# Attention's start and the first expert layer: keys on ScalarE, pair sums and a norm's root on GpSimd, queries finished in PSUM, route rows turned two experts later

## The chip, the cores and the metric

The kernel runs on all 8 cores of one Trainium2 chip. The eight cores work on four sequences, two cores to a sequence, and exchange nothing. The metric is the device time of the slowest core in microseconds (us), the median of the runs.

## The reference, cut to what matters

A macaron block over x of shape (4, 1024, 128): half a mixture-of-experts layer, causal attention, and half a mixture-of-experts layer again, each on a layer norm of x.

```python
x = x + 0.5 * ffn(layernorm(x))     # 8 experts of 128x512, top 2 of them, each token weighted by its gates
x = x + attn(layernorm(x))          # 16 heads of 8, scores * rel_emb[min(|i-j|, 16)], causal, softmax
x = x + 0.5 * ffn(layernorm(x))

q, k, v = xn @ Wq, xn @ Wk, xn @ Wv
scores = einsum('bhqd,bhkd->bhqk', q, k) * a_k      # a_k from rel_emb and the distance
attn = softmax(where(causal, -inf, scores) / sqrt(hd))
out = (attn @ v) @ Wo + bo
```

## The kernel before, in words

Engines: PE is TensorE, DVE is VectorE, ACT is ScalarE, POOL is GpSimd, SP issues DMAs. The names are as in the profile. Every engine has one instruction queue, run strictly in order; the order is written out by hand in Python loops, and engines meet through counting semaphores (`wait_ge`). A core holds 1024 tokens of one sequence as 8 tiles of 128; it owns four of them (the queries it must answer), and computes keys and values for all. Values that need more than bf16 are held as a bf16 high part and a bf16 low part, and a product is three bf16 matmuls.

**First expert layer** (`ffn_pe`, `ffn_act`, `ffn_dve` with n = 1, about 13 to 76 us). The first 512 tokens go densely through all 8 experts. Step e of PE's loop issues up(e) (12 matmuls 512 wide into banks 0 to 3), at one step `route_rows` (4 small matmuls, L573, that turn the gate weights into rows, bank 7), down(e-1) (48 matmuls 128 wide, L660 to L663), `pe_fold(e+2)` (8 float32 matmuls, L426, that fold W_out into an expert's second matrix; bank `fold_bank`: 6 for odd experts and 7 for even ones from the third on), from step 6 on `pe_group(e-6)` (L1179: turns gathered rows; banks 6, 7) and, one step after `route_rows`, `bias_sum` (L586, bank 6). `wait_bank(pe, b)` waits for the last reader of bank b: for a fold that is the DVE's `dve_fold` (L438), for a group `dve_group_lo` (L1196). For each expert ACT writes two relu copies of each of four parts (L770, L773), and DVE subtracts them (L885); ACT's next expert waits part by part for the DVE's subtraction of the one before, as there is one float32 buffer. Between these DVE works through `dve_sort` (about 50 small instructions), which also makes the gate weights for `route_rows`. POOL makes low parts of weights (L411) and scatters rows by 8 indirect DMAs (L1153); when these have landed SP loads the rows into `slots` in groups (L2015).

**Blocks** (`blocks_pe` and others, 76 to 110 us): 15 blocks of 128 gathered rows for the second 512 tokens, PE nearly always busy. POOL sends each block's rows to DRAM; when all are there SP loads them as `pairs` (L2019), two rows for each token. Between the blocks the first half of the keys and queries is projected.

**Attention** (110 to about 220 us). 16 stages (g, s): four heads of group g, the owned query tile s; first all with s = 0, 1, then all with s = 2, 3. `HALVES` lists two heads of a stage each time (two banks), with P's inserted: PE's B makes the scores, DVE's R reads them for the row maximum and writes the band next to the diagonal scaled (L1901, L1903), DVE's M takes the maximum of the stage (L1913), POOL's M splits it (L1834 to L1838, not for s = 0) and adds it to the band (L1841), PE's MP and ACT's MA put it into the queries for s > 0. The units S (PE, scores turned), exp (ACT, L1793) and PV (PE, L1764) follow one or two stages behind. `attention_events` writes one list of events, and every engine runs its own part of it in this order. At step k stand: B of half k, units, [I], [V], R of half k-1, [ID], [K], [LA], M. Extra events:
- K at steps 2 and 9: DVE's `attn_dve_keys(0, 2)` and `(0, 3)` copy a group's keys four times, masked for each head (4 instructions, L1483).
- LA at steps 4 to 8, DVE: `pairs_and_norm`: two sums (L1860) that finish the second half of x, then its layer norm: bn_stats (L328), bn_aggr, var_eps, a guess for the root, Newton steps (L344 to L352), xn (L355). After it I (PE transposes, step 10), ID (DVE's low part).
- P, at steps 14 and 15 (groups 0 and 1) and 22 and 23 (groups 2 and 3), PE: keys and queries of the second half for a group, nine matmuls (L1434 to L1436); ACT's bf16 copy (L1446) and DVE's low rows into `Kfull` (L1465) and `queries` (L1455). The half two behind uses the same banks and waits for `pr_done`.
- O: output projection of a block of stages; CS and ND its copy and normalisation (ACT L1807, DVE L1869 to L1875).

**Second expert layer** (220 to 270 us): only owned tokens; POOL's `pool_root` makes the root of its second norm (L364 to L370, 12 instructions).

## Time and profile before

| | |
|---|---|
| median of 3 runs | 272.5 us (271.82 to 285.44) |
| profiled execution | 273.38 us, its slowest core (core 7) spans 271.6 us |
| spans of the cores | 267.0 to 271.6 us, mean granted TensorE clock 0.949 to 0.974 |
| PE busy | 241.2 us, 89% of the span |
| DVE busy | 218.7 us, 81% |
| ACT busy | 171.6 us, 63% |
| POOL busy | 106.7 us, 39% |

Times on the trace are microseconds from the span's start on core 7. The profile's chain of work that ended last gives PE 66% of the span and DVE 23%. A busy share says little by itself here: DVE is full in some stretches and PE in others. In timeline rows the columns are start, duration, engine, line, operation, output<-inputs, shape, count, and in brackets the idle time before it with what ended it; ACT and PE overlap successive instructions a little, so that a sum goes by starts and not by durations.

### The profile page before, as it was taken

To read this page: it belongs to the slowest core of one execution; us is meant where nothing else is said; L and a number is where in the kernel's file an instruction comes from. 1 tells how busy PE (TensorE), PEld (TensorE's weight loads), DVE (VectorE), ACT (ScalarE), POOL (GpSimd) and SP (SyncE) were. 2 spreads that over 40 slices of the span, in tenths; PEclk is the share of its full clock that TensorE was granted. 3 is DMA by queue.
4 is the path that set the end of the run, shared out by engine and by line. 5 is a ranking of instruction groups with operands and counts; after the bars stand their busy time and mean duration, and the time that the engine had idled before them with its cause. 6 is when DMAs were issued, how large, how long until landed. Compare 5 with 4: busy or idle time off the path is not lost.

```text
span 271.6 us, 7655 instructions; the slowest of 8 cores (267.0 to 271.6 us)
## 1 busy us (share of the span) xinstructions
PE 241.2 (89%) x2993; PEld 191.2 (70%) x2993; DVE 218.7 (81%) x623; ACT 171.6 (63%) x331; POOL 106.7 (39%) x132
## 2 busy tenths in 40 slices
PE   8799947999997989569697998599999999999995
PEld 4577717777797978447476665366777768989995
DVE  4949795489998786799979879957778947988975
ACT  1587972599935567313465383246676879979981
POOL 6013078459524543337372581566643300500000
PEclk9999995999999999957999999869999999999999
DMA  5678631160000101200000000000000000000000
GB/s 142 172 224 251 186 116 39 52 137 2 4 4 29 33 30 33 77 30 2 0 2 2 1 2 0 2 0 2 4 2 4 2 0 2 2 0 5 22 0 22
DMA packets 7045, 11.14 MB, mean 41 GB/s; under 512 B 826, under 2 KB 4794, under 8 KB 7010
## 3 DMA queue, kind: packets, MB, share of 16 engines
q1 hardware_dynamic: 6242, 9.08, 12.2%
q0 software_dynamic: 768, 1.58, 1.7%
q8 instruction: 24, 0.39, 0.6%
q14 instruction: 11, 0.09, 0.1%
HBM read 7.81 MB, written 2.84 MB: 39 GB/s over the span
## 4 chain that ended last, share of the span: by engine, by line
PE 66%; DVE 23%; ACT 3%; issue 3%; DMA 2%; SPq 1%; another core or an unknown queue 1%; DVEq 0%; ACTq 0%
PE PS L1764 7%; PE PS L660 5%; PE PS L662 5%; PE PS L663 5%; PE PS L622 4%; PE PS L624 4%; PE PS L623 4%; PE PS L1747 4%; DVE shared L1903 4%; PE PS L1744 4%; PE PS L1708 3%; PE PS L426 2%; DVE stage_km L1483 2%; DMA par<-p 2%; DVE mid_lo L885 2%
## 5 line engine op out<-in xcount | busy, mean ns | idle before, releaser
L1793 ACT ACTIVATE PT<-PS 128x512 f32<-128x512 f32 x80 | 45.1, 596 | 41.3 <-PE PS L1744 23.4
L770 ACT ACTIVATE shared<-PS,par 128x256 f32<-128x256 f32 (+1 forms) x96 | 50.4, 562 | 7.1 <-PE PS L624 4.2
L885 DVE TENSOR_TENSOR mid_lo<-shared,mid_hi 128x512 bf16<-128x512 f32 (+1 forms) x64 | 47.5, 756 | 7.7 <-ACT mid_hi L777 3.0
L660 PE MATMUL PS<-weights,mid_hi 128*128 128x128 bf16 x248 | 45.1, 225 | 0.2
L662 PE MATMUL PS<-weights,mid_hi 128*128 128x128 bf16 x248 | 45.2, 225 | 0.0
L663 PE MATMUL PS<-weights,mid_lo 128*128 128x128 bf16 x248 | 45.1, 225 | 0.0
L622 PE MATMUL PS<-t_hi,weights 128*128 128x256 bf16 (+1 forms) x92 | 28.1, 305 | 1.0 <-ACT shared L770 0.7
L624 PE MATMUL PS<-t_hi,weights 128*128 128x256 bf16 (+1 forms) x92 | 28.1, 305 | 0.0
L623 PE MATMUL PS<-t_lo,weights 128*128 128x256 bf16 (+1 forms) x92 | 28.1, 305 | 0.0
L1764 PE MATMUL PS<-PT,vaug 128*32 128x128 f32 x640 | 27.0, 289 | 0.0
L660 PEld LDWEIGHTS PS<-weights,mid_hi 128*128 128x128 bf16 x248 | 25.0, 101 | 1.7 <-issue 0.7
L662 PEld LDWEIGHTS PS<-weights,mid_hi 128*128 128x128 bf16 x248 | 25.1, 101 | 0.8
L663 PEld LDWEIGHTS PS<-weights,mid_lo 128*128 128x128 bf16 x248 | 25.1, 101 | 0.0
L1705 PE MATMUL PS<-neg_bf,ident_bf 128*128 128x128 bf16 x64 | 14.1, 233 | 12.1 <-DVE mxp L1903 5.7
L773 ACT ACTIVATE mid_hi<-PS,par 128x512 bf16<-128x512 f32 x32 | 24.2, 755 | 0.0
L1841 POOL TENSOR_TENSOR shared<-shared,nmr 128x1024 f32<-128x1024 f32 x12 | 22.7, 1892 | 0.9
L1284 POOL DMA_INDIRECT pairs_d<-shared x15 | 14.8, 990 | 20.5 <-ACT shared L1264 19.3
L905 DVE SCALAR_TENSOR_TENSOR X<-PS,route,X 128x128 f32<-128x128 f32 x62 | 18.0, 342 | 3.8 <-issue 3.5
L411 POOL TENSOR_TENSOR weights<-stage_km,weights 128x512 bf16<-128x512 f32 x7 | 8.4, 1222 | 32.0 <-ACT weights L401 23.3
L1895 DVE TENSOR_REDUCE mxp<-PS 128x2 f32<-128x1024 f32 x16 | 19.4, 1221 | 1.8 <-PE PS L1708 1.3
L1708 PE MATMUL PS<-stage_km,queries 128*128 128x256 bf16 (+1 forms) x64 | 19.7, 352 | 1.1 <-DVE mxp L1903 1.1
L1903 DVE CUSTOM_DVE_ANT_0 shared<-PS,c 128x256 f32<-128x256 f32 x48 | 18.3, 418 | 1.7 <-PE PS L1711 1.7
(292 smaller groups left out, 666.6 us busy)
## 6 DMA issues: line engine op xcount, KB each, us to landing
stage_km<-w SPq DMA_DIRECT2D x6, 512.0 KB, 5.2
stage_km<-w SPq DMA_DIRECT2D x4, 256.0 KB, 4.9
slots_d<-shared SPq DMA_DIRECT2D x1, 975.0 KB, 6.8
par<-p SPq DMA_DIRECT2D x1, 904.5 KB, 6.0
shared<-slots_d SPq DMA_DIRECT2D x3, 260.0 KB, 3.7
X<-x SPq DMA_DIRECT2D x2, 256.0 KB, 3.2
h<-pairs_d SPq DMA_DIRECT2D x2, 256.0 KB, 3.1
pairs_d<-shared POOLq DMA_INDIRECT x15
```

What stands on the lines that cost most here:

```text
L622: pe.matmul(bank[ht][:, 0:width], w_h, t_hi[:, cols], start=True, stop=False)
L623: pe.matmul(bank[ht][:, 0:width], w_h, t_lo[:, cols], start=False, stop=False)
L624: pe.matmul(bank[ht][:, 0:width], w_l, t_hi[:, cols], start=False, stop=True).then_inc(f["up_full"], 1)
L660: pe.matmul(o, m_h, w2_hi[:, e, ht, :], start=(ht == 0 and t == 0), stop=False, skip_group_check=True)
L662: pe.matmul(o, m_h, w2_lo[:, e, ht, :], start=False, stop=False, skip_group_check=True)
L663: ins = pe.matmul(o, m_l, w2_hi[:, e, ht, :], start=False, stop=(ht == HT - 1), skip_group_check=True)
L770: act.activation(units_of(n, c, q, ht, ht + 1)[:, 0, :], bank[ht][:, 0:width], ACT.Relu, bias=b1[:, HT * e + ht:HT * e + ht + 1]).then_inc ...
L885: dve.tensor_tensor(lo, units, hi, ALU.subtract).then_inc(f["lo_dve"], 1)
L1708: ins = pe.matmul(bank[j][:, 0:far], QF[:, g, qs], KM[:, g, j, k0:k1_], start=not band, stop=True, skip_group_check=True)
L1764: ins = pe.matmul(bank[6][32 * j:32 * (j + 1), o], vaug[:, kt, 4 * g + j, :], PT[:, i % RING, j, :], start=(kt == 0), stop=(kt == 2 * s + ...
L1793: act.activation(PT[:, i % RING, :, :], bank[4 + i % 2].rearrange("p (j q) -> p j q", j=4), ACT.Exp).then_inc(a["exp_done"], 1)
L1903: ins = dve.tensor_tensor_reduce(out=T[:, r, j, :], in0=bank[j][:, far:far + BAND], in1=a_[:], scale=1.0, scalar=LOWEST, op0=ALU.mult, op1 ...
```

## The change

Five things, and what goes with them:
- **Route rows.** `ROUTE_AT` for the first expert layer goes from 3 to 5. `route_rows` is issued after up(5) and not after up(3); `bias_sum`, ACT's `route_copy` and DVE's `add_bias` are one step behind and go from step 4 to step 6, where `pe_group(0)` stands ahead of `bias_sum`.
- **Keys on ScalarE.** The masked key copies of groups 2 and 3 (first half) are 8 ACTIVATEs, at steps 1 and 6, and no longer 8 DVE instructions at steps 2 and 9.
- **Pair sums and root on GpSimd.** POOL does the two sums after its work for stage 1 and the 12 instructions of the norm's root after its work for stage 2. DVE does the statistics at step 6 (after R(5), ahead of M of stage 2), the guess at step 7 and, when the root is there, xn at step 9. I and ID go one step later.
- **Second half's queries finished in place.** ACT copies PE's product with the bias (`q_hi`), PE adds the low rows into the same bank by one more matmul with a diagonal matrix (`low_rows`), and ACT writes `queries` from PSUM (event L). DVE has no part in it. The banks are free for the halves two behind at `q_done`.
- **Values' bank.** The first half's values use bank 5 and not 3, and half 1 doesn't wait for them.

```diff
+        low_rows, their_query_hi = sb("low_rows", [P, P], BF16), mid_lo[:, 0, :, :]
...
-                dve.wait_ge(s_root, 1)
+                dve.wait_ge(s_root, root_by_pool)
...
-        def pool_root(pool, n, c):
-
-            ts = tiles_of(n, c)
-            pool.wait_ge(s_guess, 1)
+        def pool_root(pool, ts, turn):
+
+            done = turn - 1
+            pool.wait_ge(s_guess, turn)
...
-        ROUTE_AT = {(1, 0): 3, (1, 1): 1, (2, 0): 1, (2, 1): 4}
+        ROUTE_AT = {(1, 0): 5, (1, 1): 1, (2, 0): 1, (2, 1): 4}
...
+                act.activation(low_rows[:], ident, ACT.Identity, scale=c1[:, K1["qlo"]])
...
-        PROJECTIONS = [(c, g, query) for c in range(2) for g in range(GROUPS) for query in (False, True)]
+        PROJECTIONS = [(0, g, query) for g in range(GROUPS) for query in (False, True)]
+        PROJECTIONS += [(1, g, False) for g in range(GROUPS)]
...
+        def pe_products(pe, c, g, query, b):
+
+            x_hi, x_lo = (t[:, CHUNK * c:CHUNK * (c + 1)] for t in (t_hi, t_lo))
+            if query:
+                x_hi, x_lo = (t.rearrange("p (s two k) -> p s two k", two=2, k=P)[:, :, 1, :] for t in (x_hi, x_lo))
+            half = CHUNK // 2
+            for w, o in ((0, bank[b][:, 0:half]), (1, bank[b][:, half:CHUNK])) if query else ((2, bank[b]),):
+                pe.matmul(o, wa_hi[:, w, g, :], x_hi, start=(w != 1), stop=False, skip_group_check=query)
+                pe.matmul(o, wa_lo[:, w, g, :], x_hi, start=False, stop=False, skip_group_check=query)
+                ins = pe.matmul(o, wa_hi[:, w, g, :], x_lo, start=False, stop=True, skip_group_check=query)
+            return ins
+
+        def query_bank(g):
+            return 2 * (g % 2) + 1
+
+        def attn_pe_their_query(pe, g):
+            pe_products(pe, 1, g, True, query_bank(g)).then_inc(a["q_full"], 1)
+
+        def attn_act_their_query_hi(act, g):
+            act.wait_ge(a["q_full"], g + 1)
+            act.activation(their_query_hi[:, g, :], bank[query_bank(g)], ACT.Identity,
+                           bias=c1[:, K1["qbias"]]).then_inc(a["q_hi"], 1)
+
+        def attn_pe_their_query_low(pe, g):
+            pe.wait_ge(a["q_hi"], g + 1)
+            pe.matmul(bank[query_bank(g)], low_rows[:], their_query_hi[:, g, :], start=False, stop=True,
+                      skip_group_check=True).then_inc(a["q_low"], 1)
+
+        def attn_act_their_query(act, g):
+            act.wait_ge(a["q_low"], g + 1)
+            half = CHUNK // 2
+            act.activation(queries[:, :, g, half:CHUNK], bank[query_bank(g)].rearrange("p (w n) -> p w n", w=2),
+                           ACT.Identity).then_inc(a["q_done"], 1)
...
-            if (c, g) == (0, 2):
-                dve.wait_ge(s_bdn, BLOCKS)
-            dve.wait_ge(a["pr_done"], PER_CHUNK * c + 2 * g + 1)
+            dve.wait_ge(a["pr_done"], PER_CHUNK + g + 1 if c else 2 * g + 1)
             for j in range(4):
                 ins = dve.tensor_scalar(key_place(c, g, j), Kfull[c][:, g, :], head_of(j), None, ALU.mult)
             ins.then_inc(a["k_dve"], 1)
 
+        def attn_act_keys(act, g):
+
+            act.wait_ge(s_bdn, BLOCKS)
+            act.wait_ge(a["pr_done"], 2 * g + 1)
+            for j in range(4):
+                ins = act.activation(key_place(0, g, j), Kfull[0][:, g, :], ACT.Identity, scale=head_of(j))
+            ins.then_inc(a["k_act"], 1)
...
-            return (3, 7)[r]
+            return (5, 7)[r]
...
-        KEYS_AT, NORM_AT, NORM_STEPS, INPUT_AT_STEP, VALUES_AT = {2: 2, 9: 3}, range(4, 9), 4, 10, 15
+        KEYS_AT, NORM_AT, INPUT_AT_STEP, VALUES_AT = {1: 2, 6: 3}, {6: 3, 7: 1, 9: None}, 11, 15
...
+                if 1 <= k < len(HALVES) and HALVES[k - 1][0] is None:
+                    ev.append(("L", HALVES[k - 1][1]))
...
                     if before is None:
-                        pe.wait_ge(a["pr_done"], PER_CHUNK + 2 * g + 2)
+                        pe.wait_ge(a["pr_done"], PER_CHUNK + g + 1)
+                        pe.wait_ge(a["q_done"], g + 1)
...
-                for query in (0, 1):
-                    attn_pe_project(pe, PER_CHUNK + 2 * n + query)
+                attn_pe_project(pe, PER_CHUNK + n)
+                attn_pe_their_query(pe, n)
+            elif kind == "L":
+                attn_pe_their_query_low(pe, i)
...
-                if i == 1:
-                    wait_bank(pe, value_bank(0))
...
+                attn_act_project(act, PER_CHUNK + HALVES[i][1])
+                attn_act_their_query_hi(act, HALVES[i][1])
+            elif kind == "L":
+                attn_act_their_query(act, i)
+            elif kind == "K":
+                attn_act_keys(act, i)
...
+                if i == 1:
+                    pool.wait_ge(s_pairs, 32)
+                    theirs = X[:, THEIRS, :]
+                    for k in range(2):
+                        pool.tensor_tensor(theirs, theirs, pairs[:, k, :, :], ALU.add).then_inc(a["added"], 1)
+                        pool.wait_ge(a["added"], k + 1)
+                if i == 2:
+                    pool_root(pool, slice(TPC, 2 * TPC), 1)
...
-            dve.wait_ge(s_pairs, 32)
-            theirs = X[:, THEIRS, :]
-            for k in range(2):
-                yield from gap(dve, dve.tensor_tensor(theirs, theirs, pairs[:, k, :, :], ALU.add))
-            yield from dve_layer_norm(dve, TPC, TPC, a["xn_ready"])
-
-        late_norm = pairs_and_norm(nc.vector)
+        def norm_of_pairs(dve):
+
+            dve.wait_ge(a["added"], 2)
+            yield from dve_layer_norm(dve, TPC, TPC, a["xn_ready"], root_by_pool=1)
...
-                for query in (0, 1):
-                    attn_dve_project(dve, PER_CHUNK + 2 * g + query)
+                attn_dve_project(dve, PER_CHUNK + g)
...
-            elif kind == "K":
-                attn_dve_keys(dve, 0, i)
             elif kind == "LA":
-                if i:
+                if i is None:
                     finish(late_norm)
                 else:
-                    advance(late_norm, NORM_STEPS)
+                    advance(late_norm, i)
```

## Rows read from the trace of the kernel before

**Rows 1.** PE's waits by total, 10 to 110 us: total us, times, longest.
```profile
PE PS L573 <- DVE weights L438: 5.5, 1, 5.5
```
**Rows 2.** Windows: busy us (count) of PE, PEld, DVE, ACT, POOL; clock; DMA share; GB/s.
```profile
36.50:42.00 5.50, 0.18 (x1) 0.00 (x0) 5.43 (x16) 3.53 (x6) 4.24 (x4) 0.90 0.05 16
42.00:48.00 6.00, 5.82 (x54) 5.66 (x55) 2.45 (x6) 0.15 (x1) 5.11 (x4) 0.52 0.10 33
...
160.00:170.00 10.00, 8.33 (x105) 5.62 (x104) 9.83 (x23) 4.83 (x10) 2.96 (x6) 1.00 0.01 2
...
174.00:180.00 6.00, 5.47 (x53) 3.10 (x51) 4.89 (x17) 2.39 (x4) 2.90 (x5) 0.50 0.00 0
```
**Rows 3.** DVE's timeline, 28 to 56 us.
```profile
39.72 0.68 DVE L885 TENSOR_TENSOR mid_lo<-shared,mid_hi 128x512 bf16<-128x512 f32 x1
...
41.36 0.68 DVE L438 SCALAR_TENSOR_TENSOR weights<-PS,weights 128x512 bf16<-128x512 f32 x1
41.95 2.48 DVE L885 TENSOR_TENSOR mid_lo<-shared,mid_hi 128x512 bf16<-128x512 f32 x4
```
**Rows 4.** PE's timeline, first expert layer: fold of expert 5, group 0.
```profile
47.78 1.11 PE L426 MATMUL PS<-par,stage_km 128*128 128x128 f32 x8
...
67.30 0.61 PE L1179 MATMUL PS<-c,shared 128*128 128x128 f32 x4
```
**Rows 5.** ACT's timeline, 28 to 82 us.
```profile
49.91 0.60 ACT L433 ACTIVATE weights<-PS 128x512 bf16<-128x512 f32 x1 [7.76 <-PE PS L426]
...
57.81 0.73 ACT L770 ACTIVATE shared<-PS,par 128x512 f32<-128x512 f32 x1
...
58.95 0.75 ACT L770 ACTIVATE shared<-PS,par 128x512 f32<-128x512 f32 x1
```
**Rows 6.** SP's timeline: the load of the gathered rows.
```profile
52.77 2.03 SPq L2015 DMA_DIRECT2D shared<-slots_d  x4
```
**Rows 7.** DVE's timeline, 56 to 82 us.
```profile
59.73 4.70 DVE L885 TENSOR_TENSOR mid_lo<-shared,mid_hi 128x512 bf16<-128x512 f32 x4
...
69.52 0.75 DVE L1196 SCALAR_TENSOR_TENSOR h<-PS,par,h 128x512 bf16<-128x512 f32 x1
```
**Rows 8.** DVE's groups by shape, 111.5 to 141 us: busy us, mean ns, idle.
```profile
L1483 DVE TENSOR_SCALAR stage_km<-Kfull,c 128x512 bf16<-128x512 bf16 x12 | 5.1, 491 | 0.0
```
**Rows 9.** DVE's timeline in attention.
```profile
119.15 1.42 DVE L1860 TENSOR_TENSOR X<-X,h 128x512 f32<-128x512 f32 x2
...
122.94 1.83 DVE L344 TENSOR_TENSOR newton<-rstd 128x4 f32<-128x4 f32 x1
...
140.74 0.16 DVE L1913 TENSOR_REDUCE nmax<-mxp 128x4 f32<-128x4 f32 x1
...
158.06 0.74 DVE L1455 SCALAR_TENSOR_TENSOR queries<-pr_hi,c,PS 128x512 bf16<-128x512 bf16 x1
...
161.14 2.52 DVE L1895 TENSOR_REDUCE mxp<-PS 128x2 f32<-128x1024 f32 x2
```
**Rows 10.** POOL's timeline in attention: band sums of stages 0 and 2, a bias sum.
```profile
116.75 1.89 POOL L1841 TENSOR_TENSOR shared<-shared,nmax 128x1024 f32<-128x1024 f32 x1 [5.03 <-DVE nmax L1913]
...
126.48 1.89 POOL L1841 TENSOR_TENSOR shared<-shared,nmax 128x1024 f32<-128x1024 f32 x1 [1.73 <-DVE nmax L1913]
128.33 0.73 POOL L1848 TENSOR_TENSOR X<-X,par 128x256 f32<-128x256 f32 x1
```
**Rows 11.** POOL's timeline: first and last of `pool_root`'s 12 instructions.
```profile
230.85 0.30 POOL L364 TENSOR_TENSOR newton<-rstd 128x2 f32<-128x2 f32 x1 [17.80 <-DVE rstd L334]
...
235.34 0.20 POOL L370 TENSOR_TENSOR rstd<-rstd,newton 128x2 f32<-128x2 f32 x1
```
**Rows 12.** ACT's timeline: the two projection copies of group 3.
```profile
159.09 1.34 ACT L1446 ACTIVATE pr_hi<-PS,c 128x512 bf16<-128x512 f32 x2 [0.59 <-PE PS L1436]
```
**Rows 13.** PE's timeline: P of group 0; half 25's first matmuls.
```profile
140.54 0.38 PE L1434 MATMUL PS<-t_hi,wa_hi 128*128 128x512 bf16 x1
...
161.78 0.60 PE L1708 MATMUL PS<-stage_km,queries 128*128 128x512 bf16 x2
```

More of the change, by code:

```diff
@@ L274, in build @@
             "xn_ready", "tr_full", "hi_ready", "lo_ready", "x_biased", "pr_full", "pr_hi", "pr_done", "k_ready",
-            "k_dve", "v_full", "v_ready", "nmax_ready", "m_chain", "m4_ready", "nm_ready", "mt_full", "mt_done", "td_ready", "s_full",
+            "k_dve", "k_act", "q_full", "q_hi", "q_low", "q_done", "v_full", "v_ready", "nmax_ready", "m_chain", "m4_ready", "nm_ready", "mt_full", "mt_done", "td_ready", "s_full",
             "exp_done", "pv_done", "cs_ready", "ctxn_ready",
-            "o_full", "x_added")}
+            "o_full", "x_added", "added")}
         b_full = [sem(f"attn_b_full{u}") for u in range(2)]
@@ L316, in pe_blank, with dve_layer_norm @@
                 pe.matmul(bank[3][:, 0:TILES * PAIR], blank[:, 0:P], blank, start=True, stop=True)
-        def dve_layer_norm(dve, t0, tiles, xn_ready, root_by_pool=False, step=1, second_load=None):
+        def dve_layer_norm(dve, t0, tiles, xn_ready, root_by_pool=0, step=1, second_load=None):
             ts = slice(t0, t0 + step * (tiles - 1) + 1, step)
@@ L372, in pool_root @@
                 if step < NEWTON_STEPS - 1:
-                    pool.wait_ge(s_root_step, step + 1)
+                    pool.wait_ge(s_root_step, (NEWTON_STEPS - 1) * done + step + 1)
         def pe_transpose_tiles(pe, b, t0, tiles, xn_ready, seen, tr_full, step=1, column=0):
@@ L945, in ffn_dve @@
                             dve.wait_ge(a["x_added"], LAST_BLOCK + 1)
-                            norm = dve_layer_norm(dve, *CHUNKS[2][1], F[2]["xn_ready"], root_by_pool=True, step=step_of(2, 1))
+                            norm = dve_layer_norm(dve, *CHUNKS[2][1], F[2]["xn_ready"], root_by_pool=2, step=step_of(2, 1))
                             small = islice(norm, 4)
@@ L1398, in proj_bank @@
                 return 6 if query else 7
-            return 2 * (g % 2) + int(query)
+            return 2 * (g % 2)
         ATTN_INPUT_BANK = (7, 7)
@@ L1428, in attn_pe_project @@
                 wait_bank(pe, b)
-            x_hi, x_lo = (t[:, CHUNK * c:CHUNK * (c + 1)] for t in (t_hi, t_lo))
-            if query:
-                x_hi, x_lo = (t.rearrange("p (s two k) -> p s two k", two=2, k=P)[:, :, 1, :] for t in (x_hi, x_lo))
-            half = CHUNK // 2
-            for w, o in ((0, bank[b][:, 0:half]), (1, bank[b][:, half:CHUNK])) if query else ((2, bank[b]),):
-                pe.matmul(o, wa_hi[:, w, g, :], x_hi, start=(w != 1), stop=False, skip_group_check=query)
-                pe.matmul(o, wa_lo[:, w, g, :], x_hi, start=False, stop=False, skip_group_check=query)
-                ins = pe.matmul(o, wa_hi[:, w, g, :], x_lo, start=False, stop=True, skip_group_check=query)
-            ins.then_inc(a["pr_full"], 1)
+            pe_products(pe, c, g, query, b).then_inc(a["pr_full"], 1)
             if c == 0:
@@ L1453, in attn_dve_project @@
             if query:
-                half = CHUNK // 2
-                dve.scalar_tensor_tensor(out=queries[:, :, g, half * c:half * (c + 1)], in0=hi.rearrange("p (w n) -> p w n", w=2),
+                dve.scalar_tensor_tensor(out=queries[:, :, g, 0:CHUNK // 2], in0=hi.rearrange("p (w n) -> p w n", w=2),
                                          scalar=c1[:, K1["qlo"]], in1=src.rearrange("p (w n) -> p w n", w=2),
@@ L1879, in dve_event @@
                 g = HALVES[i][1]
-                for query in (0, 1):
-                    attn_dve_project(dve, PER_CHUNK + 2 * g + query)
+                attn_dve_project(dve, PER_CHUNK + g)
                 if g == 0:
@@ L2038, in _ @@
             attention_pool(pool)
-            pool_root(pool, 2, 1)
+            pool_root(pool, tiles_of(2, 1), 2)
         @block.vector
```

24 lines of the change are left out of this document (15 added, 9 removed).

## The prediction

> **What bounds the kernel now.** I read PE's waits first, then windows with the granted clock, then the timelines of the engines around each wait. The reader should see two places. In the first expert layer PE has one large wait, 5.5 us ahead of the route rows [rows 1]; DVE is full in that stretch, PE does nothing, and behind it PE runs for 6 us at a granted clock of 0.52, that is mostly at 1.2 GHz of its two levels, 1.2 and 2.4 [rows 2]. From then to the blocks PE has no wait worth a row. In the first half of attention (114 to 141 us) DVE works without a gap and PE waits for it; that stretch ends with the maximum of stage 5 at 140.74 [rows 9] and PE's first projection of the second half at 140.54 [rows 13]. Around 160 to 170 DVE is full again, 9.83 of 10 us [rows 2]; from 180 on PE is the bound. So the change has to be priced in three places, and what is saved or lost in each passes to the end.
>
> **Route rows.** They wait for bank 7, whose reader is DVE's fold of expert 4, 41.36 to 42.0 [rows 3]. Moved to step 5, they no longer stand ahead of down(2). That needs DVE's four subtractions of expert 2, the last at 39.72 to 40.3 [rows 3]; the first three parts can be multiplied before, a quarter remains (0.65 us), so PE reaches fold(5) at about 41.05. It reached it at 47.78 [rows 4]: 6.7 us gained, 4.2 of waiting and 2.5 because down(2) ran at half clock. ACT, which sat 7.76 us for that fold [rows 5], and DVE follow. From fold(5) to group(0) PE took 67.30 - 47.78 = 19.5 us [rows 4], bias rows of 0.55 in it, now route rows of 0.3: group(0) at 60.3. Can the rest follow that fast? ACT's pair of copies takes 58.95 - 57.81 = 1.14 us [rows 5], 4.6 for an expert, against PE's 6.3: yes. DVE's fold of expert 6, for which the new route rows wait, follows ACT's by 50.3, and PE gets there at 50.7: no wait. The gathered rows are asked for at 52.77 [rows 6], by POOL's scatters and DVE's sort, which don't move; they land some 4 us later, before 60.
>
> The new wait is one step on. The bias rows at step 6 stand behind `pe_group(0)`, and both use bank 6: they wait for DVE's `dve_group_lo(0)`, which is behind all of ACT's and DVE's work for expert 6. Before, that instruction stood at 69.52 [rows 7], 2.2 us after group(0), and nobody waited for it. PE's up(6) ends at 57.2; ACT's four pairs run 55.6 to 60.2, then weights for attention (0.6), `low_rows` (0.3) and the group's copy, 61.6. DVE's four subtractions take 2.48 us [rows 3] or, beside POOL's weight and bias work, 4.70 [rows 7]; POOL's work now lies at 51.4 to 63, so I take the second: 57.05 to 61.8, a cast of 0.4, the group's low part 62.2 to 62.9. Queued behind PE's waiting instruction are up(7) and everything after. Wait 62.9 - 60.75 = 2.15, bias rows 0.4: up(7) starts at 63.3 where it started at 67.7. **Gain 4.4 us.** Bounds: 5.2 if the wait is 1.4, as with DVE's faster subtractions; 1.4 if both the sparse stretch of 36 to 41 us and the new wait drop the clock, priced by the 174 to 180 row [rows 2], where 6 us at 0.50 cost up to 3. Two stretches of half that length make 3. The blocks behind are PE's, so the gain stays.
>
> **DVE's relief at the start of attention.** Removed up to 141 us: two of the three groups of key copies, of which three took 5.1 us, and a group that doesn't meet POOL takes 1.1, so 3.9 at most [rows 8]; pair sums 1.4; the root's first instruction 1.83 [rows 9], held up by POOL's band sum, and its other small ones 1.5, 3.3 in all. Together 8.6 us. If DVE stays the only bound, that is the gain.
>
> I don't think that it stays. POOL now works in the same chain: band sum of stage 0, split and band sum of stage 1, pair sums, band sum of stage 2, root, a bias sum, and only then stage 3. The order of events has DVE wait for the pair sums at step 6 *ahead of* the maximum of stage 2, and for the root at step 9 ahead of R(9). Walk it: without the key copies stage 0's maximum comes 1.05 us earlier, POOL starts at 115.7 in place of 116.75 [rows 10]. DVE's R(2) and R(3) (1.3 us each) end at 118.2; POOL has split by 119.2, its band sum (1.89 [rows 10]) ends at 121.1. The pair sums, 128x512 in float32: POOL's nearest rows are 1.89 for twice as many columns and 0.73 for half as many [rows 10], so 0.95 to 1.4; I take 1.1, two with their semaphores 2.3, end 123.4. DVE has done R(5) by about 120.9 and waits 2.5 us; behind it stand the statistics (1.5), the maximum of stage 2 (125.0; POOL acted on it at 126.48 before [rows 10]) and R(6). POOL: band sum 125.1 to 127.0, root. The same 12 instructions took 235.54 - 230.85 = 4.7 us [rows 11], two of them held up; unhindered 0.275 each, 3.3. DVE is waiting here and hinders nothing: 130.35, and bias sum 131.1. DVE has done R(8) by 128.6, waits 1.75, xn to 131.6. PE waits for the split of stage 3 until 131.6, then scores, units and the transposes I, end 136.1; ACT's copy and DVE's low part follow, 137.4; split of stage 5, and P of group 0 on PE at 138.35. It was 140.54 [rows 13]: **gain 2.2 us** of the 8.6. Bounds: 8.6, and a loss of 1 if POOL's sums cost 1.4 and the root 4.7. Where the relief goes: into waits for POOL at steps 6 and 9. ScalarE's 8 key copies (0.55 each, as half a pair [rows 5]) lie at 113.1 to 115.3, where ACT was idle, and after the exp of unit 3; cover gone they cost 2.2 a group. The values' bank costs and gives nothing: half 1 waited for it on PE, but DVE came to that half later.
>
> The Trainium skill's GPSIMD Engine Reference (section Engine selection) puts two-input elementwise work at about twice VectorE's time. DVE's two took 1.42, so by that page 2.8, and this place would gain 1.7 in place of 2.2. No row here shows float32 sums of this shape on POOL.
>
> **Queries finished in place.** DVE saves 4 times 0.66 to 0.74 [rows 9]. But the banks are free later: before, after ACT's copy and one DVE instruction; now after ACT's copy, PE's matmul (0.25), and a second ACT copy (0.55), and ACT is in order. At steps 14 to 16 that copy stands behind the values' copy: half 16 starts 1.3 later, half 17 0.5 later than it would; DVE's saving doesn't help, the bank binds. **Loss 0.5.** At steps 22 to 25 it costs more. Counting from P of group 2 (155.8), ACT's copies of both groups end after 4.5 us (two take 1.34 and end at 160.4 [rows 12]); then group 2's second copy, 5.05, half 24 at 5.15, units, and group 3's second copy stands behind two exps and the copy CS: 8.2. Half 25 at 8.3; it was at 161.78, so 5.96 [rows 13]. DVE's R(24) and R(25) ran back to back from 161.14 [rows 9]; now DVE waits 1.7 between them in a stretch where it was full. **Loss 2.3**; bounds 0.5 (only the copies' own time) and 3. Late next is ND of block 1, and all of 165 to 178.
>
> **Sum.** -4.4 - 2.2 + 0.5 + 2.3 = -3.8 us. The profiled execution's own time is 273.38, span 271.6; the sum makes it 269.6. It stands 0.9 above the median of 272.5, so the median becomes 268.7.
>
> **Rivals.** *DVE's relief counts in full*: DVE was full for 27 us, and if POOL's sums or the planner's slack are kinder than I walk, the first half gains 7 to 8.6 and the later losses shrink: 262 to 265. Against: the maximum of stage 2 waits for POOL by the order itself. *The front gain is taken back*: the clock falls in the sparse stretch and after the new wait, or POOL's contention stretches DVE more; front gain 1 to 2: 271 to 272.5. For: the clock stood at 0.52 for 6 us after the old wait. *Slower*: the one mechanism is the banks' return by ACT. Four groups finish through ACT's queue; if each costs the 2.3 of the last, and the DVE-full stretch is extended by each, that is 9.2 against 6.6 gained: 275. It decides from 1.65 us a group. For: `q_done` is on PE's path four times; against: at steps 14 to 16 only about 0.5 is left of it. *No effect of moving the rows*: if bank 7's fold of expert 6 binds just as that of expert 4 did, PE waits at step 5 instead; the front gain is then 2 and the time 271. Against: DVE has its sort behind it by then.
>
> **Chances.** Forecast 0.47; full relief 0.17; front gain taken back 0.2; rows wait at step 5 0.07; slower 0.09. The forecast's own range, by its bounds, is 266 to 271.5. Leaving out half of the full relief and the slower case, the range is 264.0 to 272.8. Two per cent, about what a measurement of this kernel can tell from no change, is 5.45 us. Faster by more takes all of the full relief and a fifth of the forecast: 0.28. Slower by more, past 277.9, is the far end of the slower case: 0.03. Within: 0.69.
>
> **What would show it.** Right: PE's wait ahead of L573 of 5.5 us gone and down(2) starting near 36.6; fold(5) near 41 and group(0) near 60; a PE wait of about 2 us ahead of the bias rows; DVE waits for POOL of some 2.5 us ahead of bn_stats and 1.7 ahead of xn; the projections' P 2 us earlier relative to the end of the blocks; PE waiting for ACT ahead of halves 24 and 25, DVE idle between R(24) and R(25). Wrong: no DVE waits for POOL (full relief); a granted clock of 0.5 in 38 to 45 or 60 to 68 (gain taken back); a PE wait at the new route rows; PE waits for ACT ahead of halves 16 and 17 over 1.6 us each (slower).

## The result, and the profile after

The changed kernel takes 280.9 us (median of 4 runs, 279.96 to 281.65) where the kernel before takes 272.5: ratio 1.029, 95% interval 1.023 to 1.035, so it is slower. (The ratio leaves out the runs in which one half of the chip ran slower than usual, and compares 279.96 and 280.26 with 271.82 and 272.50.) Forecast were 268.7 us and a range of 264.0 to 272.8. The profiled execution took 279.96 us, its longest span is core 7's. Spans by core, us:

| core | 0 | 1 | 2 | 3 | 4 | 5 | 6 | 7 |
|---|---|---|---|---|---|---|---|---|
| before | 269.6 | 268.3 | 267.0 | 267.3 | 268.0 | 270.2 | 269.2 | 271.6 |
| after | 271.1 | 272.6 | 271.0 | 270.6 | 274.7 | 275.2 | 276.2 | 278.2 |

Cores 0 to 3 lose 1.5 to 4.3 us, cores 4 to 7 lose 5.0 to 7.0. The two halves of the chip have to be read apart. In the new file the lines of before stand one or more lower: L573 is L574, L426 L427, L438 L439, L885 L886, L1179 L1180, L1196 L1197, the bias rows L587, the pair sums (now POOL) L1896.

**First expert layer.** PE's waits, 46 to 76 us, of core 7 (engine, line waited for, us in total, times, longest):

```profile
PE PS L574 <- DVE weights L439: 3.5, 1, 3.5
PE PS L587 <- DVE h L1197: 2.4, 1, 2.4
```

and of core 0:

```profile
PE PS L587 <- DVE h L1197: 2.8, 1, 2.8
PE PS L1180 <- DVE weights L439: 0.6, 1, 0.6
```

The wait of [rows 1] is gone, and two took its place. The second was forecast (2.15). The first stands ahead of the route rows at their new place, on cores 4 to 7 (2.3 to 3.5 us) and not on cores 0 to 3. PE's timeline of core 7 has the fold of expert 5 at 40.89, against 47.78 in [rows 4] (first line), and core 0's has group 0 and what follows it (the other lines):

```profile
40.89 1.11 PE L427 MATMUL PS<-par,stage_km 128*128 128x128 f32 x8
```

```profile
62.58 0.63 PE L1180 MATMUL PS<-c,shared 128*128 128x128 f32 x4 [0.63 <-DVE weights L439]
65.98 0.26 PE L587 MATMUL PS<-b_hi,routeT 40*128 40x128 bf16 x1 [2.77 <-DVE h L1197]
...
67.33 0.63 PE L624 MATMUL PS<-t_lo,weights 128*128 128x512 bf16 x1 [0.34 <-issue]
```

The windows of core 0 (columns as in [rows 2]) show the clock behind the wait:

```profile
64.00:68.00 4.00, 1.68 (x10) 1.21 (x12) 3.56 (x9) 0.00 (x0) 3.55 (x5) 0.70 0.01 2
68.00:72.00 4.00, 4.00 (x10) 1.37 (x9) 1.39 (x2) 3.48 (x6) 0.00 (x0) 0.50 0.00 0
```

PE is busy 1.68 of 4 us, and then for four it is granted 0.50, the lower of its two levels. One 512-column matmul takes 0.63 there and the next begins 0.43 later, and the recorded part of up(7), 11 of its 12 matmuls, lasts from 67.33 to 72.02. On core 7 the same happens a step earlier as well, behind the first wait:

```profile
52.00:56.00 4.00, 1.70 (x16) 1.54 (x17) 2.05 (x5) 3.17 (x6) 3.92 (x5) 0.68 0.34 82
56.00:60.00 4.00, 4.00 (x40) 4.00 (x38) 3.48 (x5) 2.65 (x6) 3.82 (x4) 0.50 0.83 185
```

Why that first wait? ACT's timeline shows it: core 3 reads the fold of expert 6 at 48.13, and core 7, whose PE issued the same fold at 47.10, at 52.83:

```profile
48.13 0.65 ACT L434 ACTIVATE weights<-PS 128x512 bf16<-128x512 f32 x1
```

```profile
52.83 0.60 ACT L434 ACTIVATE weights<-PS 128x512 bf16<-128x512 f32 x1 [4.36 <-remote]
```

PE's fold ended at 47.10 + 1.11 = 48.21. The trace has the semaphore's increment that ACT waits for at 52.81, 4.6 us later, and on core 3 at 48.08, 14 ns after the fold's end. So the signal came 4.6 us late on core 7, and 3.4 to 4.4 on the other three cores of that half, while POOL issued its eight scatters (L1154, 38.9 to 51.5 on core 7) and they landed. DVE waited in the same way: 2.4 us ahead of its add (L906) at 51.30.

**Attention.** DVE's waits, 112 to 142 us, core 7, and the POOL instructions that they are for:

```profile
DVE bn L329 <- POOL X L1896: 2.9, 1, 2.9
DVE queries L1483 <- ACT pr_hi L1475: 1.4, 1, 1.4
DVE t_lo L1419 <- ACT t_hi L1413: 1.3, 1, 1.3
DVE xn L356 <- POOL rstd L371: 1.1, 1, 1.1
```

```profile
125.59 2.63 POOL L1896 TENSOR_TENSOR X<-X,h 128x512 f32<-128x512 f32 x2
...
131.95 0.20 POOL L365 TENSOR_TENSOR newton<-rstd 128x4 f32<-128x4 f32 x1
...
135.03 0.20 POOL L371 TENSOR_TENSOR rstd<-rstd,newton 128x4 f32<-128x4 f32 x1
```

The pair sums took DVE 1.42 for both [rows 9] and take POOL 2.63. DVE's busy time from 112 to 141 us fell from 27.86 to 20.99 us, but much of that became waiting. PE's waits, 140 to 176 us, core 7, show the queries:

```profile
PE PS L1752 <- ACT queries L1453: 2.2, 2, 1.2
PE PS L1749 <- ACT queries L1453: 1.8, 2, 1.1
PE PS L1752 <- DVE mxp L1955: 0.6, 1, 0.6
```

Four waits for ACT's second copy, two at halves 24 and 25 (1.03 and 1.19), two at halves 16 and 17 (1.05 and 0.78). Behind those at halves 16 and 17 the granted clock fell on cores 4 and 7 and on no other. Core 7 and then core 5, which did the same work:

```profile
149.00:151.00 2.00, 0.95 (x13) 0.62 (x11) 1.90 (x5) 1.08 (x2) 0.00 (x0) 1.00 0.00 0
...
153.00:155.00 2.00, 2.00 (x11) 1.72 (x8) 1.37 (x5) 0.60 (x1) 0.00 (x0) 0.50 0.03 8
```

```profile
149.00:151.00 2.00, 0.98 (x9) 0.62 (x9) 1.73 (x6) 0.69 (x2) 0.00 (x0) 1.00 0.00 0
151.00:153.00 2.00, 2.00 (x30) 1.63 (x30) 1.67 (x9) 0.81 (x2) 0.00 (x0) 1.00 0.03 8
```

From P of group 0 to P of group 2 core 5 takes 16.32 us and core 7 17.93; before, both took 15.28.

### The profile page after: what moved, and what is told of

Read it like the earlier page. It is cut to its first block, busy times and chain, and to the rows that moved or that the text cites. A ratio compares the mean times of both kernels' runs of the same rounds, so it can differ in the third digit from the quotient of the medians.

```text
span 278.2 us, 7670 instructions; the slowest of 8 cores (270.6 to 278.2 us)
## 1 busy us (share of the span) xinstructions
PE 244.8 (88%) x2997; PEld 193.9 (70%) x2997; DVE 210.9 (76%) x602; ACT 179.2 (64%) x344; POOL 112.2 (40%) x146
## 3 DMA queue, kind: packets, MB, share of 16 engines
q1 hardware_dynamic: 6242, 9.08, 12.2%
## 4 chain that ended last, share of the span: by engine, by line
PE 64%; DVE 15%; ACT 9%; issue 4%; POOL 3%; another core or an unknown queue 2%; DMA 2%; SPq 1%; DVEq 0%; ACTq 0%
PE PS L1808 7%; PE PS L1788 5%; PE PS L1791 4%; PE PS L661 4%; PE PS L664 4%; PE PS L663 4%; PE PS L623 4%; PE PS L1752 3%; PE PS L624 3%; PE PS L625 3%; ACT shared L771 2%; PE PS L427 2%; DMA par<-p 2%; DVE mid_lo L886 2%
## 5 line engine op out<-in xcount | busy, mean ns | idle before, releaser
L771 ACT ACTIVATE shared<-PS,par 128x256 f32<-128x256 f32 (+1 forms) x96 | 48.8, 545 | 8.9 <-PE PS L625 6.0
L886 DVE TENSOR_TENSOR mid_lo<-shared,mid_hi 128x512 bf16<-128x512 f32 (+1 forms) x64 | 46.4, 732 | 10.1 <-ACT mid_hi L774 5.4
L623 PE MATMUL PS<-t_hi,weights 128*128 128x256 bf16 (+1 forms) x92 | 28.8, 313 | 1.0 <-ACT shared L771 0.7
L624 PE MATMUL PS<-t_lo,weights 128*128 128x256 bf16 (+1 forms) x92 | 28.8, 313 | 0.0
L625 PE MATMUL PS<-t_hi,weights 128*128 128x256 bf16 (+1 forms) x92 | 28.6, 311 | 0.0
L1808 PE MATMUL PS<-PT,vaug 128*32 128x128 f32 x640 | 26.8, 288 | 0.0
L1749 PE MATMUL PS<-neg_bf,ident_bf 128*128 128x128 bf16 x64 | 14.5, 238 | 11.3 <-DVE mxp L1955 6.5
L774 ACT ACTIVATE mid_hi<-PS,par 128x512 bf16<-128x512 f32 x32 | 22.5, 703 | 0.0
L906 DVE SCALAR_TENSOR_TENSOR X<-PS,route,X 128x128 f32<-128x128 f32 x62 | 19.6, 463 | 2.8 <-remote 2.4
L1788 PE MATMUL PS<-c,shared 128*128 128x128 f32 x128 | 20.8, 303 | 0.3 <-POOL shared L1889 0.3
L1808 PEld LDWEIGHTS PS<-PT,vaug 128*32 128x32 f32 x640 | 15.7, 113 | 5.8 <-issue 2.2
```

The costliest lines, as they stand in the source:

```text
L623: pe.matmul(bank[ht][:, 0:width], w_h, t_hi[:, cols], start=True, stop=False)
L624: pe.matmul(bank[ht][:, 0:width], w_h, t_lo[:, cols], start=False, stop=False)
L625: pe.matmul(bank[ht][:, 0:width], w_l, t_hi[:, cols], start=False, stop=True).then_inc(f["up_full"], 1)
L771: act.activation(units_of(n, c, q, ht, ht + 1)[:, 0, :], bank[ht][:, 0:width], ACT.Relu, bias=b1[:, HT * e + ht:HT * e + ht + 1]).then_inc ...
L886: dve.tensor_tensor(lo, units, hi, ALU.subtract).then_inc(f["lo_dve"], 1)
L1788: ins = pe.matmul(bk[:, o], T[:, t % RING, j, P * (kt - 2 * s):P * (kt - 2 * s + 1)], ident, start=(j == 0), stop=True, is_transpose=True, ...
```

## The experiments

To compare runs whose cores start at different moments, I cut PE's timeline into stretches. The table gives means of four cores, "early" those whose signals come in time, "late" the other four. (Three chips served: e1 to e4 and e9 to e11 ran on one, e5 to e8 on a second, e12 to e14 on a third. Late are cores 0 to 3 in e5 to e8, and cores 4 to 7 in all others, before and after too.) **Front** is from the first fold to the blocks' first products, **start** from the first score matrix to P of group 0, **16/17** from there to P of group 2, **24/25** from there to the second block's products with wo, **attention** from the first score matrix to the products up of layer 2. Early / late, us. e7 and e13 are the same kernel on two chips: their fronts differ by 0.0 and 0.4, their starts by 0.0 and 1.1, their attention by 0.7 and 1.4, so a smaller difference of start or attention between two runs is not shown. The columns 16/17 and 24/25 repeat far better. A first matmul that is missing from a trace shifts them by up to 0.2; on matmuls that every trace has, 16/17 is 15.28 on every core before and 16.32 with the queries in place, or 17.9 on the one or two cores of such a run where the clock fell, and 24/25 is 10.21 and 12.60.

| run | front | start | 16/17 | 24/25 | attention | ratio to before (95%) |
|---|---|---|---|---|---|---|
| before | 63.8 / 64.1 | 28.9 / 30.1 | 15.1 / 15.1 | 10.2 / 10.2 | 108.4 / 109.5 | 1 |
| after | 65.4 / 67.2 | 27.8 / 29.7 | 16.3 / 17.1 | 12.4 / 12.4 | 110.1 / 113.3 | 1.029 (1.023 to 1.035) |
| e1 | 63.9 / 64.4 | 28.0 / 29.8 | 16.7 / 16.7 | 12.4 / 12.4 | 111.4 / 113.2 | 1.013 (1.007 to 1.019) |
| e2 | 64.5 / 67.0 | 28.8 / 30.1 | 15.1 / 15.1 | 10.2 / 10.2 | 107.9 / 108.8 | 1.007 (1.002 to 1.012) |
| e3 | 59.2 / 62.9 | 27.4 / 29.1 | 16.7 / 16.7 | 12.4 / 12.4 | 110.4 / 112.6 | 1.005 (1.000 to 1.010) |
| e4 | 58.9 / 63.1 | 28.8 / 30.0 | 15.1 / 15.1 | 10.2 / 10.2 | 108.2 / 108.8 | 0.994 (0.989 to 0.999) |
| e5 | 59.1 / 62.5 | 27.7 / 29.3 | 16.0 / 15.7 | 10.2 / 10.2 | 108.4 / 109.1 | 0.995 (0.989 to 1.000) |
| e6 | 58.9 / 62.4 | 28.8 / 30.2 | 16.3 / 16.7 | 12.4 / 12.4 | 112.0 / 113.0 | 1.011 (1.006 to 1.017) |
| e7 | 59.0 / 62.6 | 27.0 / 28.3 | 15.1 / 15.1 | 10.2 / 10.2 | 105.8 / 107.2 | 0.989 (0.973 to 1.005) |
| e8 | 66.7 / 66.3 | 28.8 / 30.0 | 15.1 / 15.1 | 10.2 / 10.2 | 107.9 / 109.1 | 1.004 (0.999 to 1.009) |
| e9 | 62.1 / 63.6 | 26.8 / 28.7 | 15.1 / 15.1 | 10.2 / 10.2 | 106.0 / 108.3 | 0.990 (0.980 to 1.000) |
| e10 | 58.9 / 63.3 | 28.3 / 29.1 | 15.6 / 15.7 | 10.2 / 10.2 | 107.1 / 108.4 | 0.989 (0.979 to 0.999) |
| e11 | 59.1 / 62.5 | 29.8 / 31.3 | 15.7 / 15.7 | 10.2 / 10.2 | 109.4 / 110.5 | not known |
| e12 | 59.5 / 62.8 | 29.7 / 31.0 | 15.1 / 15.1 | 10.2 / 10.2 | 109.2 / 110.4 | 1.001 (0.997 to 1.005) |
| e13 | 59.0 / 63.0 | 27.0 / 29.4 | 15.1 / 15.1 | 10.2 / 10.2 | 106.5 / 108.6 | 0.990 (0.986 to 0.995) |
| e14 | 59.1 / 63.3 | 28.9 / 30.2 | 14.5 / 14.5 | 10.1 / 10.1 | 107.7 / 107.9 | 0.990 (0.981 to 0.999) |

**e1 and e2: either half alone.** The change with the route rows put back (`(1, 0): 3`), and the kernel before with only this:

```diff
-        ROUTE_AT = {(1, 0): 3, (1, 1): 1, (2, 0): 1, (2, 1): 4}
+        ROUTE_AT = {(1, 0): 5, (1, 1): 1, (2, 0): 1, (2, 1): 4}
```

> The change with the route rows of the first layer's first chunk put back into the fourth expert (step 3), so the attention's edits stand alone. Theory A (the trace of after shows both parts losing: from the first score matrix to the layer-2 products +0.7 us on core 0, +2.7 on core 7, up to +4.7 on core 4): 274 to 277 us, ratio 1.005 to 1.018. Theory B (the attention's edits are worth the 3.8 us that the prediction's sum gave only to the front, and the loss is all in the front): ratio 0.995 to 1.00. Theory C (the loss is all in the attention): ratio 1.025 or more, as the whole change.

> The kernel before with only the route rows moved from step 3 to step 5. Theory A (banks and clock: the new wait of the bias rows on bank 6, 2.4 to 2.8 us, and the granted clock of 0.50 behind it take back more than the move gives): the first block's rows 0.4 to 3.8 us later by core, as in the trace of after, the whole 1 to 3 us longer, ratio 1.004 to 1.012. Theory B (the prediction's front: 4.4 us earlier): ratio 0.984. Theory C (the loss is all here): ratio 1.025.

Theory A in both. The attention's edits alone cost 1.3%, the moved rows alone 0.7%. Neither half is the whole, and the two add up to 2.0% where the change cost 2.9; no run shows where the rest comes from.

**e3 and e4: bank 6 taken away.** The first layer's bias rows go into bank 7, in the whole change (e3) and in e2 (e4):

```diff
-                wait_bank(pe, 6)
+                b = 7 if n == 1 else 6
+                wait_bank(pe, b)
...
-                reader[6] = (f["b2_added"], c + 1)
+                reader[b] = (f["b2_added"], c + 1)
```

> The whole change with the first layer's bias rows put into bank 7, so that they no longer wait for the h of expert 7 on VectorE. Theory A (bank 6's wait of 2.4 to 2.8 us and the low clock behind it, 2.1 us in the products up of expert 7 and 0.5 to 1 in the bias rows, are the front's loss): block 0's rows 4 to 5.5 us earlier than in the whole change, ratio to before 1.009 to 1.014. Theory B (the clock falls anyway, from the wait of the route rows on cores 4 to 7 and from the blocks' own waits): 0 to 2.5 us earlier, ratio 1.02 to 1.03.

> The kernel before with the route rows at step 5 and the first layer's bias rows in bank 7. Theory A (the prediction's idea was right and only bank 6 spoiled it): 267.5 to 271 us, ratio 0.982 to 0.995. Theory B (the second wait has nothing to do with bank 6 and the late releases on cores 4 to 7 set the end): ratio 0.998 to 1.008.

Theory A in both for the front, though in e4 at the weak end of its range: theory B's late signals set the end there too. e3's ratio, 1.005, is better than the 1.009 to 1.014 expected. The front shrinks by 6.2 us on the early cores (65.4 to 59.2) and 4.3 on the late ones. In e3 the bias rows follow group 0 at once, up(7) begins 1.1 us after it, and core 0's clock holds:

```profile
61.52 0.63 PE L1181 MATMUL PS<-c,shared 128*128 128x128 f32 x4 [0.62 <-DVE weights L439]
62.09 0.23 PE L588 MATMUL PS<-b_hi,routeT 40*128 40x128 bf16 x1
...
62.64 0.39 PE L624 MATMUL PS<-t_hi,weights 128*128 128x512 bf16 x1
```

```profile
64.00:68.00 4.00, 4.00 (x56) 3.29 (x55) 3.86 (x10) 4.00 (x8) 2.64 (x3) 1.00 0.02 6
68.00:72.00 4.00, 4.00 (x72) 3.99 (x71) 3.90 (x11) 0.99 (x2) 1.16 (x1) 1.00 0.00 0
```

From group 0 to group 1 the early cores take 6.4 us instead of 12.2: the wait that was forecast (2.8 here) and as much again for the clock behind it (5.8 - 2.8 = 3.0; up(7)'s 12 matmuls at 0.43 us from start to start instead of 0.22 are 2.5 of it). Against before, the moved rows are now worth 4.9 us on the early cores and 1.0 on the late ones, and the late ones set the time.

A wait does not always bring the clock down. Core 4 of e4 waited 3.2 us ahead of the route rows, up to 53.99, and its granted clock stayed at 1.00 all the way from 48 to 72 us; on the other three late cores of e4 it fell to 0.50 to 0.69 in a stretch of 4 us behind that wait. Core 4:

```profile
52.00:56.00 4.00, 2.01 (x35) 1.94 (x36) 2.27 (x3) 3.47 (x7) 3.92 (x5) 1.00 0.51 126
56.00:60.00 4.00, 3.95 (x38) 2.91 (x37) 3.81 (x9) 4.00 (x10) 3.82 (x4) 1.00 0.51 144
```

**e5 and e6: the queries.** e5 is e3 with the second half's queries given back to DVE (`for query in (0, 1): attn_dve_project(dve, PER_CHUNK + 2 * g + query)`, and so on ACT and PE); e6 is e4 with only the queries in place.

> Run e3 (the whole change, bias rows in bank 7) with the second half's queries finished by VectorE as in the kernel before; keys on ScalarE, pair sums and root on GpSimd stay. From the first score matrix to the layer-2 products e4 (no attention edits) takes 107.9, 108.0 and 108.7 us on cores 0, 4 and 7, and e3 (all of them) 111.9, 113.5 and 112.5. Theory A (the queries in place cost it: halves 16 and 17, and 24 and 25, where TensorE waits for ScalarE's copy, its own low matmul and a second copy): this stretch comes out at 106 to 108 us, 4 to 5 less than e3, and the kernel is 1 to 2 us faster than e4. Theory B (the moved keys, sums and root cost it): 110 to 112 us, little less than e3.

> Run e4 (the kernel before, route rows at step 5, bias rows in bank 7) with the second half's queries finished in place and nothing else of the attention moved: keys, pair sums and root on VectorE as before. (The first half's values take bank 5 as in the change, which these queries need.) Theory A (queries in place cost it): the stretch from the first score matrix to the layer-2 products 111 to 113 us, 3 to 5 above e4's, ratio to before 1.005 to 1.015. Theory B: within 1 us of e4's, ratio 0.990 to 0.998.

Theory A: alone they cost 3.8 and 4.2 us of the attention (e6 against e4), and 1.7% of the time. Inside the change they cost 2.0 and 3.5 (e3 against e5), less than the 4 to 5 expected. And e5, with the moved keys, norm, sums and root together, has e4's attention (108.4 and 109.1 against 108.2 and 108.8) and its time (ratio 0.995 against 0.994), not the 1 to 2 us less that theory A had: what they earn at the start they lose behind it.

**e14: the chain cut.** e6 without ACT's first copy and PE's low matmul:

```diff
-                attn_act_their_query_hi(act, HALVES[i][1])
-            elif kind == "L":
                 attn_act_their_query(act, i)
...
-            act.wait_ge(a["q_low"], g + 1)
+            act.wait_ge(a["q_full"], g + 1)
```

> Run e6 (queries in place alone) with the chain of each query group cut to one step: ScalarE copies the products straight into the queries, without its first copy and TensorE's low matmul. This leaves out the low part and the bias of the second half's queries, so their scores are not the reference's. In e6 a group's bank comes free behind products, copy, low matmul, copy, and the stretches around the groups take 16.3 to 16.7 us (e4: 15.1) and 12.4 us (e4: 10.2). Theory A (the length of the chain that TensorE waits for, two copies and a matmul on a ScalarE that also has the exponentials, is the cost): 15 to 15.5 and 10.2 to 10.8 us, and from the first score matrix to the layer-2 products within 1 us of e4. Theory B (ScalarE's load or the order of the products is the cost): above 16 and 11.5 us still.

Theory A, even a bit better: 14.5 and 10.1. PE's waits, 135 to 175 us on core 5, of e6 and then of e14, where those for ACT's queries are gone:

```profile
PE PS L1753 <- ACT queries L1454: 2.2, 2, 1.2
...
PE PS L1750 <- ACT queries L1454: 0.8, 1, 0.8
```

```profile
PE PS L1748 <- DVE mxp L1937: 2.9, 3, 2.3
PE PS L1751 <- DVE mxp L1945: 1.3, 2, 0.7
PE PS L1748 <- DVE mid_hi L1494: 0.7, 1, 0.7
```

So the two steps that were cut, ACT's first copy and PE's low matmul, are the cost. That each group's chain is shorter and that ACT has one copy less to do went together here, so this run doesn't part the two.

**e7 and e13: only the keys on ACT**, on top of e4. The keys stood at steps 1 and 6, as in the change (the expectation names the old steps), and the first values in bank 5, which e6 has too and which alone moved nothing there (start 28.8 and 30.2).

> Run e4 with nothing but the two groups' keys moved to ScalarE (at steps 2 and 9, where VectorE made them; norm and pair sums stay on VectorE in their old steps). The prediction's step: 5.1 us of VectorE are freed at the start, and TensorE waits there for VectorE. Theory A (VectorE is the bound at the start and takes the relief): from the first score matrix to the second half's first products 1.5 to 3 us less than e4's 28.6 (core 0) and 30.0 (core 7). Theory B (ScalarE's 5.1 us of keys hold back its exponentials, so that TensorE waits for those): 0 to 1 us less, or more than e4.

> Run e7 once more with more rounds, beside e12 on the same chip, since its ratio (0.973 to 1.005) left open whether it is faster than the kernel before. Theory A (its trace: 2.4 and 1.6 us less than e4 from the first score matrix on, and e4 0.6% under the kernel before): ratio 0.984 to 0.992. Theory B (the slowest core hides it): 0.993 to 1.00.

Theory A in e7: the start is 1.8 and 1.7 us shorter. In e13, the same kernel on another chip, it is 1.8 and 0.6 shorter, and the attention 1.7 and 0.2. e13 does make it certain that this kernel, with route rows and bias rows moved too, beats the kernel before: ratio 0.990 (0.986 to 0.995), 271.9 us against 274.7 on that chip. What the keys alone add over e4 (0.994, 0.989 to 0.999) is not certain from the times. e9 and e10 have like ratios with wider intervals, so no best version is shown among the three.

**e10, e11 and e12: norm, sums and root**, each on top of e7. e10 moves the norm's steps:

```diff
-        ... {4: 4, 5: 4, 6: 4, 7: 4, 8: None}, 10, 15
+        ... {6: 6, 7: 6, 8: 6, 9: None}, 11, 15
```

e11 adds `pool.tensor_tensor(theirs, theirs, pairs[:, k, :, :], ALU.add)` behind stage 1 to e10; e12 is e7 with only `pool_root(pool, slice(TPC, 2 * TPC), 1)` behind stage 1, norm in steps 4 to 8.

> Run e7 with the norm of the second half in the change's steps (6 to 9, input at 11, instead of 4 to 8 and 10), pair sums and root still on VectorE. Against e7, run e5 (the same with pair sums and root on GpSimd) is 1.9 to 2.6 us longer from the first score matrix to the layer-2 products, 0.7 to 1.0 of it before the second half's first products and 0.6 to 0.9 behind. Theory A (GpSimd's slower sums and root, for which VectorE waits, cost it): this run is within 0.7 us of e7. Theory B (the later steps cost it): this run is as e5, 1.5 to 2.6 us longer than e7.

> Run e10 with the pair sums alone on GpSimd, root on VectorE. Theory A (VectorE's wait for the sums, 2.95 us on core 7 of the change's trace, costs what they free, 1.4 us of VectorE in two adds, and more): 0.5 to 1.5 us longer than e10. Theory B (the root's twelve dependent GpSimd operations, 3.3 us, are the costly part): within 0.5 us of e10.

> Candidate for the best: run e7 (the kernel before, route rows at step 5, bias rows in bank 7, two groups' keys on ScalarE, norm in its old steps) with the root of the second half's norm on GpSimd behind the second stage, and the pair sums left on VectorE. Against e10, putting the sums on GpSimd cost 2.1 to 2.3 us and the root on GpSimd as well gave 1.0 to 1.4 back. Theory A (the root is worth moving, the sums are not): 0.5 to 1.3 us shorter than e7 from the first score matrix to the layer-2 products (e7: 105.8 on the four early cores, 107.2 on the late ones). Theory B (in the old steps VectorE waits for the root's twelve dependent operations): 0.5 to 2 us longer than e7.

e10: 1.3 and 1.2 us longer than e7 over the attention, but only 0.6 longer and 0.2 shorter than e13, the same kernel as e7. Between the theories, and within the difference of two chips. One part is the same on every core: 16/17 takes 15.8 in e10 (and e11) where e7 and e13 have 15.28, so the norm's later steps cost 0.5 there before anything moves to POOL. e11: 2.3 and 2.1 more than e10 on the same chip, over even theory A's 0.5 to 1.5. e12 was a miss: it loses 2.7 and 1.8 against e13 on the same chip (3.4 and 3.2 against e7). DVE waits 1.2 for the root (first line, core 5, 104 to 150 us), and PE then waits for the band sum that POOL does behind the root, where e13 has 0.2 (second and third line, PE, e12 and e13):

```profile
DVE xn L356 <- POOL rstd L371: 1.2, 1, 1.2
```

```profile
PE PS L1779 <- POOL shared L1878: 2.0, 1, 2.0
```

```profile
PE PS L1779 <- POOL shared L1878: 0.2, 1, 0.2
```

**e8: the late signals.** e4 with `if e == 6: pool_scatter(pool)` in place of `e == 5`.

> Run e4 with the scatter of the rows into the slots (eight indirect transfers that GpSimd issues, landed by 53) issued one expert later, behind the low weights of expert 6. On cores 4 to 7 TensorE's signals of 48 to 53 us reach the other engines up to 4.4 us late, on cores 0 to 3 not. Theory A (the scatter's traffic on that die holds them up): VectorE's add of expert 5's rows and ScalarE's gate of expert 5 no longer wait for a late signal, TensorE's wait for the route rows on cores 4 to 7 (2.3 to 3.5) is gone, and a like delay shows later, near 54 to 60. Theory B (something else, bound to the time or to the weights' transfers): the same late signals at 48 to 53 us. Its price in either: the slots' rows come about 2.5 us later, which may delay the first groups by 0 to 2 us.

Theory A, at a higher price than expected. POOL's last scatter went out at 62.92 on core 1 (52.77 in e4) since it stood behind the low weights of expert 6. The late signal at 48 to 53 us is gone on all eight cores, and PE's wait for the route rows with it. Another came some ten later: the fold of expert 7 reached ACT 3.6 to 8.3 us late on cores 0 to 3 and in time on cores 4 to 7. ACT's read of it, on core 1 (late) and core 5 (early):

```profile
66.25 0.60 ACT L433 ACTIVATE weights<-PS 128x512 bf16<-128x512 f32 x1 [8.89 <-remote]
```

```profile
57.84 0.60 ACT L433 ACTIVATE weights<-PS 128x512 bf16<-128x512 f32 x1 [0.58 <-PE PS L426]
```

The rows for the slots came so late (PE on core 5 waited 6.1 us for them) that both kinds of core lost 3 to 8 us of the front.

**e9: route rows at step 6**, on top of e7.

> Run e7 (the kernel before, two groups' keys on ScalarE, bias rows in bank 7) with the route rows at step 6 instead of 5, a candidate for the best. On the four cores whose signals come late TensorE waits 2.3 to 3.5 us at the route rows for VectorE's read of bank 7 (the fold of expert 6), and the first block's rows come 3.6 us later than on the other four (62.6 against 59.0 from the first fold). Theory A (that wait is the whole loss of the late cores): at step 6 bank 7 has long been read, the late cores gain 2 to 3.5 us, ratio 0.975 to 0.988. Theory B (the late signals hold the products up through ScalarE's gate of expert 5 as well): TensorE waits elsewhere for the same signals and the late cores gain under 1 us.

Neither theory. As theory A had it, the wait at the route rows is gone and the late cores reach the fold of expert 7 3.6 us sooner, but they end the front 1.0 later than e7 (0.3 later than e10, which has e7's front and ran on e9's chip). PE now waits 2.1 to 2.5 us ahead of the bias rows on every core (core 5, 46 to 76 us), and the early cores lose 3.1:

```profile
PE PS L588 <- DVE h L1198: 2.5, 1, 2.5
PE PS L1181 <- DVE weights L439: 0.9, 1, 0.9
```

## Why the prediction was wrong, step by step

- **Fold of expert 5 at 41.05**: 40.89. Held, and the sparse stretch of 36 to 41 us did not drop the clock, as it stood at 1.00 there on core 0.
- **"DVE's fold of expert 6 ... PE gets there at 50.7: no wait."** Failed on four cores of eight: 2.3 to 3.5 us, with a low clock behind it, because PE's signals came late. This was the rival given 0.07, and of another cause than named there. On the slowest cores it is the largest miss. Counted from the first fold, group 0 was to come 7.0 us earlier (60.3 against 67.30). It came 4.9 earlier on the early cores, 1.7 on the late ones and 0.7 on core 7. A sign of it was in the rows: ACT's read of expert 5's fold began at 49.91 [rows 5], 1.0 us after PE's fold ended at 47.78 + 1.11 [rows 4]. On cores 4 to 7 of that trace this lag is 0.4 to 1.8, on cores 0 to 3 it is 0.04. In the kernel before it cost little: from the fold of expert 5 to that of expert 6 PE took 6.2 to 7.2 us on cores 4 to 7 (core 7: 6.4) and 6.2 on the others, and the fronts of both kinds of core were alike (63.8 and 64.1).
- **The wait of the bias rows, 2.15.** The wait was sized nearly right, 2.4 to 2.8, but priced without its clock: the step "up(7) starts at 63.3" was followed by full-speed products. The clock cost 3.0 us more on the early cores. The bound for that case, a gain of 1.4, shared 3 us between two stretches; one stretch took it all. From group 0 to group 1, forecast at +2.55 for wait and bias rows, it took 6.5 more than before on the early cores and 4.8 on the late ones. That is the largest miss on the early cores.
- **The front, -4.4.** It is the sum of these two steps: -4.9 + 6.5 = +1.6 on the early cores, -1.7 + 4.8 = +3.1 on the late ones, -0.7 + 4.8 = +4.1 on core 7. The rival "front gain taken back" had the right mechanism for the second step, and still had the front as a gain.
- **DVE's relief at the start, -2.2.** Measured -1.1 and -0.4 (after against before). DVE's two waits for POOL were there, 2.9 and 1.1 for the forecast 2.5 and 1.75. Mis-sized was their balance, as far as runs on different chips can part it: the keys give 1.8 on the early cores (0.6 to 1.7 on the late ones), the norm's later steps cost something (e10 against e7 1.3 and 0.8, against e13 1.3 and -0.3), sums and root on POOL together about nothing here (e5 against e10, -0.6 and +0.2) and 1.3 and 0.7 over the whole attention, which is no more than two chips differ by. The 1.1 taken for each sum should have been 1.3, as the two took 2.63. By the factor of about two in the Trainium skill's GPSIMD Engine Reference, section Engine selection, they would be 2.8, an estimate; the trace agrees, 2.63 against DVE's 1.42.
- **Queries in place, +0.5 at halves 16 and 17.** Mis-sized: +1.0 where the clock held (15.28 to 16.32), since PE waits 0.8 to 1.1 for each of the two banks and DVE's saving doesn't lie on the path. On two cores of the change, core 7 among them, it was +2.6 (17.93), as the granted clock fell to 0.50 behind the waits; the prediction had no term for that. **+2.3 at halves 24 and 25**: +2.4, held. Another 0.2 to 0.4 came behind (e6 against e4).
- **The sum, -3.8.** On core 7, whose span grew by 6.6: front +4.1, start -1.0, halves 16 and 17 +2.6, halves 24 and 25 +2.4, up to layer 2 -1.0, the rest -0.5. The prediction summed one core's path, from a trace in which that core's late signals cost it 0.2 us.
- **Range.** It ended at 272.8 because "slower" was tied to one mechanism, the banks' return through ACT. What happened was two losses at once, the front's and the queries', each larger than its term, and a gain at the start half as large as forecast or less.
